# One more wait in SyncE's program: store and load are issued once the stacked keys have landed

## The diff under test

SyncE waits for the pass's stacked keys (the same count of the same semaphore that TensorE waits for) before it issues the store and the load, in every pass that has a stage b and a store or a load behind it. The small transfers of the maxima come after that in its order, as before. The rest of the diff gives the count 32 a name.

```diff
+STACKED = 2 * 16
@@
-        signal("k_stacked", 2 * 16)
+        signal("k_stacked", STACKED)
@@ body of SyncE
                     stack(r)
                 if r.i == 1:
                     constant_rows(1)
+                if "b" in r.stages and ("f" in r.stages or "x" in r.stages):
+                    sp.wait_ge(sems["k_stacked"], r.nth("k_stacked", STACKED, "b"))
+                    sp.nop(nofuse=True)
                 if "f" in r.stages:
                     store(r)
                 if r.i >= 0 and "x" in r.stages:
                     load(r)
@@ logits of TensorE
-                    pe.wait_ge(sems["k_stacked"], r.nth("k_stacked", 2 * 16, "b"))
+                    pe.wait_ge(sems["k_stacked"], r.nth("k_stacked", STACKED, "b"))
```

## The program it belongs to

```python
x = x + 0.5 * ffn(layernorm(x), wg, W, b)          # 8 experts, one per token, capacity 512
x = x + attn(layernorm(x), w_qkv, w_out, b_out)
x = x + 0.5 * ffn(layernorm(x), wg, W, b)

# attn: blocks of 64 queries against 192 neighbouring keys, masked to a window of 64,
# plus softmax attention to every 64th key
logits = einsum('bnqhd,bnkhd->bhnqk', qb, kn) * scale
out_local = einsum('bhnqk,bnkhd->bnqhd', softmax(where(valid, logits, NEG)), vn)
out_global = einsum('bhng,bghd->bnhd', softmax(einsum('bnhd,bghd->bhng', q, kg) * scale), vg)
out = (out_local + out_global) @ w_out + b_out
```

## The kernel as it stood

| | before |
|---|---|
| median of 3 runs | 446.53 us (446.38 to 449.09) |
| the profiled execution: its time, its span | 447.0 us, 444.8 us |
| busy share of PE, DVE, ACT, POOL | 80%, 76%, 56%, 39% |
| mean granted TensorE clock | 0.937 of full |
| chain that ended last, by engine | PE 37%, DVE 26%, DMA 21%, ACT 7% |
| chain, line `ks<-k_parts` | 14% of the span |
| issue to landing, median: `ks`, `x`, `y` | 7.8, 5.3, 4.3 us |

### One profiled run, no edit

One profiled execution on the slowest core, in us unless ns is written; L12 is line 12 of the kernel. 1 busy time (PEld: TensorE's weight loads), 2 busy tenths in 40 slices (PEclk: granted clock), 3 DMA queues, 4 the chain that ended last, 5 costly groups with the idle time before them and its releaser, 6 DMA issues.

```text
span 444.8 us, 11629 instructions
## 1 busy us (share of the span) xinstructions
PE 356.5 (80%) x4419; PEld 241.3 (54%) x4419; DVE 336.5 (76%) x969; ACT 249.0 (56%) x600; POOL 175.2 (39%) x255
## 2 busy tenths in 40 slices
PE   0284786987797989989988898999999895899573
PEld 0222634764683568547654666466747574676320
DVE  6754678487968896889788978896699665966553
ACT  0332431773386549755875487657865792385223
POOL 4435032204122436244733464357245731033316
PEclk9996677899999989999999999999999996999859
DMA  5700495082019000910074005500540063000000
GB/s 168 167 29 0 125 155 123 6 175 33 3 53 158 2 3 5 181 50 3 4 152 78 4 4 134 75 3 3 136 72 4 4 149 59 4 4 26 0 25 24
DMA packets 26724, 26.75 MB, mean 60 GB/s; under 512 B 3885, under 2 KB 22381, under 8 KB 26669
## 3 DMA queue, kind: packets, MB, share of 16 engines
q1 hardware_dynamic: 26668, 26.01, 27.9%
HBM read 17.09 MB, written 8.91 MB: 58 GB/s over the span
## 4 chain that ended last, share of the span: by engine, by line
PE 37%; DVE 26%; DMA 21%; ACT 7%; issue 5%; POOL 1%; SPq 1%; DVEq 0%; POOLq 0%; ACTq 0%
DMA ks<-k_parts 14%; DVE xn L1063 7%; PE bank_S L678 7%; DMA k_parts<-k 5%; ACT scaled L863 5%; DVE rmax L1212 4%; PE bank_T L570 4%; PE bank_Y L623 4%; PE bank_Y L614 3%; PE bank_O L697 3%; PE bank_Y L616 3%; PE bank_Y L615 3%; PE bank_T L560 2%; DVE st L1033 2%; PE bank_T L602 2%
## 5 line engine op out<-in xcount | busy, mean ns | idle before, releaser
L863 ACT ACTIVATE scaled<-bank_Y,gms 128x128 f32<-128x128 f32 x336 | 94.0, 378 | 76.7 <-PE bank_Y L616 75.9
L678 PE MATMUL bank_S<-qx,ks 114*128 114x128 f16 (+1 forms) x1024 | 76.3, 225 | 19.4 <-DMA ks<-k_parts 12.2
L1212 DVE TRANSPOSE_TENSOR_REDUCE rmax<-bank_S 128x32 f32<-128x1024 f32 x64 | 77.4, 1228 | 7.8 <-PE bank_S L678 7.8
L678 PEld LDWEIGHTS bank_S<-qx,ks 114*128 114x128 f16 (+1 forms) x1024 | 64.6, 101 | 33.0 <-DMA ks<-k_parts 16.6
L878 ACT ACTIVATE pr<-bank_S 128x1024 f32<-128x1024 f32 x64 | 65.0, 1030 | 18.6 <-PE bank_S L678 17.9
L476 POOL TENSOR_TENSOR twos<-scaled 128x256 f32<-128x256 f32 x32 | 24.3, 760 | 98.1 <-ACT scaled L863 98.1
L462 POOL TENSOR_TENSOR rstd<-ve,mhalf 128x4 f32<-128x4 f32 x24 | 24.5, 1020 | 91.1 <-DVE ve L1041 91.1
L614 PE MATMUL bank_Y<-we_hi,xt_lo 128*128 128x512 f16 x128 | 51.9, 406 | 7.1 <-DVE odd L1141 3.1
L615 PE MATMUL bank_Y<-we_hi,xt_hi 128*128 128x512 f16 x128 | 51.6, 403 | 0.0
L616 PE MATMUL bank_Y<-we_lo,xt_hi 128*128 128x512 f16 x128 | 51.3, 401 | 0.0
L1063 DVE TENSOR_SCALAR xn<-x,mv,rstd 128x128 f32<-128x128 f32 x96 | 46.2, 572 | 5.5 <-POOL rstd L462 5.5
(11 more groups left out here) (117 smaller groups left out, 687.9 us busy)
## 6 DMA issues: line engine op xcount, KB each, us to landing
ks<-k_parts SPq DMA_DIRECT2D x16, 384.0 KB, 7.8
k_parts<-k SPq DMA_DIRECT2D x8, 432.0 KB, 2.9
q_parts<-q SPq DMA_DIRECT2D x8, 384.0 KB, 2.4
qx<-q_parts SPq DMA_DIRECT2D x16, 192.0 KB
ks<-in_k_rows SPq DMA_DIRECT2D x2, 1056.0 KB
qx<-in_q_rows SPq DMA_DIRECT2D x2, 1056.0 KB
x<-in_x SPq DMA_DIRECT2D x8, 256.0 KB, 5.3
out<-y SPq DMA_DIRECT2D x8, 256.0 KB, 4.3
```

The source lines that it names most:

```text
L678: last = nc.tensor.matmul(bank[s][:, c * P:(c + 1) * P], ks[pb][0:rows, c, n % 2, (n // 2) * P:(n // 2 + 1) * P], qx[pb][0:rows, c, :, n * ...
L863: last = nc.scalar.activation(scaled[f][:, t % 2, slot, :], bank[n][:, (e - first) * P:(e - first + 1) * P], ACT.Copy, scale=gms[:, t, f, ...
L1212: nc.vector.tensor_reduce(rmax[:, n // 4, :, n % 4, :], bank[s][:, :].rearrange("p (h v q) -> p h v q", v=2, q=32), AX.X, ALU.max, apply_t ...
```

## Expected

The prediction took TensorE's waits for the keys, on the chain of waits, as the bound the change meets, with VectorE and ScalarE partly pacing behind. 446.5 - 3.5 = 443.0 us, 8 times in 10 between 439.5 and 447.0.

## On the chip

New time over old: 0.9937, so faster.

| | before | after |
|---|---|---|
| median of 20 runs | 447.48 us (444.42 to 449.98) | 444.79 us (441.58 to 447.29) |
| span of the profiled execution | 444.8 us | 441.5 us |
| TensorE idle in front of the first logits until the keys landed | 12.2 us | 9.6 us |

The ratio after to before is 0.9937, 95% interval 0.9914 to 0.9960: the kernel is 0.63% faster, some 2.8 us.

The account below looks back on a forecast made before the run.

Parts of the forecast that it names:

- The place: TensorE in front of each pass's first attention logits, idle 12.2 us over eight passes until the stacked keys landed.
- The price of the traffic: Store or load sharing DMA engines with the keys: 256 KB in the way costs about 0.8 to 1 us.
- the keys land 8 us earlier in sum: Key transfers: both store and load follow in two passes, one in six, so some 8 us earlier landing in sum.
- "4.4 us" and "5.6 us": Pass around 181 us: store issued 4.4 us and load 5.6 us after the first keys, which are still moving.
- I count 5 us of the 12.2: TensorE's idle before its keys: some passes idle less than the keys gain, so 5 us of 12.2 counted.
- about 3.5 us through: Behind the keys VectorE and ScalarE partly set the pace, so about 3.5 us reaches the end.
- The other side: DMA queue drains in issue order, keys never delayed; late store holds GpSimd 0.2 us a pass: 448 us, no separate chance.
- Charging nothing for the later start of load and store: Moved transfers start some 5 us later; load wanted next pass, store before y's next write: no cost charged.

## Review

### Why the prediction was right, and where its terms were not

The main cause: before the change, in five of the eight passes the 256 KB load of the next input was queued behind the stacked keys while they were still moving, and the keys then landed about half a microsecond later; TensorE stood waiting for them, so nearly all of it reached the end. Each pass can be timed from the query transfer, which opens the round trip of queries and keys through DRAM, to TensorE's first logits, which need the keys. In three traces with that load behind the keys (the kernel before, only the store waiting, one more load) these five passes took 67.59, 66.26 and 65.80 us, 66.55 on average; in the four traces with the load held back (by the change, and by a wait on the load alone), cut to 2 KB, or moved they took 64.11, 63.34, 64.58 and 64.09 us, 64.03 on average. The difference is 2.5 us, 0.5 us a pass. A fourth trace with the load behind the keys, that with one more store, gave 65.25 us, again above all four. The kernel gained 0.63%, 2.8 us. With the load cut to 2 KB and no wait at all the kernel ran at 0.9945 of the time before, and with the load moved 25 us behind the keys, again without the wait, at 0.9907: the wait counts only because it moves the load. These two kernels gained a second thing, 1.0 to 1.5 us in the first pass of their traces, where the small transfers of the maxima no longer queued behind the load; the change does not have it.

- The place was right. The prediction put the gain in TensorE's idle time in front of the first logits, 12.2 us in all; it fell to 9.6 us.
- The price of the traffic was mis-sized, and partly put on the wrong transfer. The prediction said that "256 KB in the way costs about 0.8 to 1 us", for a store as for a load, and that the keys land 8 us earlier in sum. It read this off three key transfers: 9.93 us with both behind, 8.90 with a store, 7.82 with a late store. After the change keys with nothing behind them take mostly 8.7 to 9.1 us, so the 8.90 held no cost of the store. The three passes with a store alone did not get shorter (38.25 to 38.37 us), and when only the store waited the kernel took 1.0027 of the time before. The load costs 0.5 us a pass, and the keys came 3.4 us earlier in sum in the traces of before and after, 2.5 by all traces together. The 7.82 us did not come of a late store: it was issued 4.75 us behind the keys there, as in the pass with 8.90. What differs is that the keys were issued 1.5 us behind the queries instead of 1.1; in the third pass, where they were issued 2.7 us behind before and 1.8 after, they took 7.58 and 7.88 us. The "4.4 us" and "5.6 us" after the first keys are counted from the key transfer on the chain, which is the second; from the first it is 4.8 and 6.0 us, which changes nothing in the sum.
- "I count 5 us of the 12.2" was too much, 2.6 us, and "about 3.5 us through" took too little of it, since 2.8 us came through. The two errors went against each other, so it is in part luck that 443.0 us was near and that the range from 439.5 to 447.0 held the 444.79 us.
- The other side, that the DMA engines drain their queue in the order of issue so that nothing is won, was half right. One more load of 256 KB, issued directly behind the keys, took 9.2 us to land, where such a load alone takes 2.9, and did not make the keys later in the five passes that had a load already (65.80 us against 67.59); in the other three it may have (39.36 against 38.25, where 39.23 was seen without any load). In the first pass 2,112 KB of constant rows stand directly behind the keys, and the logits still began 9.28 us after the keys' issue once the load was held back, against 9.51 us in the next pass. The Trainium skill's page "DMA: Bandwidth & Descriptors", section "Queues, rings and completion order", says that each engine consumes the descriptors of a ring in order. The landing times here agree: 9.2 us behind the keys, 2.9 us alone. By that order alone the load would have cost nothing, and the 0.5 us a pass measured here decides against it as the whole account.
- Charging nothing for the later start of load and store was right: they take 2.9 and 2.3 us now instead of 5.3 and 4.3, and a load issued 25 us behind the keys cost nothing either. What the prediction did not look at is a later transfer that TensorE waits for, the maxima in the first pass. It waited 2.24 us at the logits that need them, against 1.57 before; behind them the granted clock was 0.78 of full against 0.86, and the stretch from the first logits of that pass to the next round trip took 28.17 us against 27.17. With the load alone held back it took 28.49 us.

What stays open is how the load delays the keys. Its bytes alone do not set the delay: 256 KB more behind the keys added nothing in the passes that had a load already, while a cut to 2 KB took the delay away. In the first pass, with the constant rows between keys and load, the times with the load and without overlap (13.06 to 13.64 us against 12.75 to 13.14), so that pass does not say whether the load must follow closely. Whether it is that some of the DMA engines finish their part of the keys early and start on the load while others still move keys was not tried. It also stays open why a store does not do it.

### What to carry to other kernels

Where an engine stands waiting for a transfer, look at what is queued behind that transfer, not only ahead of it, and issue bulk loads that nobody needs soon after it has landed; a wait or a later place in the program both do this. Look also at the next small transfer that is waited for, since a bulk load that stands in front of it costs there. Price such a change by passes that differ in one transfer only, and have at least one pass with nothing behind it: single transfers scattered here by several tenths of a microsecond, as much as the effect. Traces of several variants cut at the same two points gave the answer that the times alone, with intervals of 0.3% either way, did not.

### What the runs showed of the hardware

- The 256 KB load, issued 2.6 to 7.4 us behind the first keys on the same queue, delayed them by some 0.5 us a pass (66.55 against 64.03 us over five passes). A store of the same size, issued 4.8 to 5.1 us behind, did not: over three passes 38.25, 39.23, 38.22 and 38.75 us in four traces with stores behind the keys, 38.37 and 38.35 us in two with none.
- In passes that have a load already, a second one did not add to the delay: the five passes took 65.80 us with two loads behind the keys, against 67.59 and 66.26 us with one.
- A transfer behind others lands when they are done: the store took 4.3 us behind the keys and 2.3 us alone, the load 5.3 and 2.9. Small transfers too: from the issue of the first 8 KB of maxima in pass 1 to that of the transfer which waits for them went 3.68 us before, 2.21 us with the load cut to 2 KB and 4.45 us with one more load.
- A kernel can get slower by more load traffic although the transfer in front of it is not later in sum: one more load a pass cost 0.56%, with 105.16 us over the eight passes against 105.84. In its trace one window ran at a granted clock of 0.89, between the levels of 1.2 and 2.4 GHz on average, where the kernel before had the full 2.4 GHz, and took 29.45 us against 28.15; TensorE had idled 3.06 us before it, against 2.67 us. With only the store waiting, the same window was granted 0.90 and took 29.44 us, behind 3.03 us of idling.
